# First row tiles transposed by TensorE, feed-forward pieces one weight tile earlier, a fifth staging buffer

**Profile.** One profiled execution on the slowest core, in us unless ns is written; L12 is line 12 of the kernel. 1 busy time (PEld: TensorE's weight loads), 2 busy tenths in 40 slices (PEclk: granted clock), 3 DMA queues, 4 the chain that ended last, 5 costly groups with the idle time before them and its releaser, 6 DMA issues.

```text
span 579.3 us, 8506 instructions; the slowest of 8 cores (574.4 to 579.3 us)
## 1 busy us (share of the span) xinstructions
PE 521.5 (90%) x2972; PEld 243.1 (42%) x2972; DVE 484.6 (84%) x539; ACT 376.2 (65%) x314; POOL 65.8 (11%) x86
## 2 busy tenths in 40 slices
PE   2363367999999999999999999999999999999995
PEld 0323344444444444444444444444444444444442
DVE  6768988999788888888888979797989898979566
ACT  3659869895785858575857676666666666765331
POOL 2011010111010101010101010100101010101000
PEclk9999999999999999999999999999999999999999
DMA  6999982549655554637474655567555555543113
GB/s 172 324 318 171 284 265 74 145 119 255 227 139 208 146 217 131 234 109 222 141 208 156 187 178 182 181 183 182 162 174 163 165 173 182 181 110 110 72 74 145
DMA packets 80971, 102.39 MB, mean 177 GB/s; under 512 B 70306, under 2 KB 70370, under 8 KB 70754
## 3 DMA queue, kind: packets, MB, share of 16 engines
q1 hardware_dynamic: 71680, 51.91, 35.2%
q0 software_dynamic: 6832, 49.29, 22.9%
q10 hardware_dynamic: 2418, 0.66, 0.5%
HBM read 51.53 MB, written 33.55 MB: 147 GB/s over the span
## 4 chain that ended last, share of the span: by engine, by line
PE 72%; DVE 14%; issue 6%; DMA 5%; ACT 2%; DVEq 0%; POOL 0%; ACTq 0%; SPq 0%; POOLq 0%
PE ffnps L628 67%; DVE wstat L373 4%; DMA stg<-Wff 3%; PE zps L610 3%; PE zps L592 2%; DVE stats L395 2%; DMA xT<-v 2%; DVE wT L390 1%; ACT wq L223 1%; DVE zs L452 1%; DVE y L432 1%; DMA wcrS<-Wcr 1%; DVE xn L440 1%; DVE ub L455 0%; DVE v L417 0%
## 5 line engine op out<-in xcount | busy, mean ns | idle before, releaser
L628 PE MATMUL ffnps<-wT,xT 128*128 128x512 f16 x2016 | 446.1, 380 | 0.0
L628 PEld LDWEIGHTS ffnps<-wT,xT 128*128 128x128 f16 x2016 | 193.6, 98 | 241.7 <-issue 15.8
L432 DVE SCALAR_TENSOR_TENSOR y<-ffnps,stats,brep 128x1024 f16<-128x1024 f32 x63 | 80.7, 1281 | 34.1 <-PE ffnps L628 34.0
L269 ACT ACTIVATE zs<-zps,stats 128x1024 f16<-128x1024 f32 x64 | 70.2, 1101 | 59.9 <-PE zps L610 51.6
L238 ACT ACTIVATE q<-ub 128x2048 f32<-128x2048 f32 x32 | 61.0, 1905 | 43.0 <-DVE stats L395 38.8
L254 ACT ACTIVATE xn<-v,stats 128x2048 f16<-128x2048 f16 x32 | 63.8, 1996 | 34.0 <-DVE zs L446 34.0
L455 DVE TENSOR_TENSOR ub<-zs,ub 128x2048 f32<-128x2048 f16 x31 | 71.1, 2293 | 3.2
L395 DVE TENSOR_REDUCE stats<-q 128x1 f32<-128x2048 f32 x32 | 72.8, 2276 | 0.0
L243 ACT ACTIVATE q<-ub,stats 128x2048 f32<-128x2048 f32 x32 | 64.0, 2001 | 2.6
L275 ACT ACTIVATE y<-y 128x2048 f16<-128x2048 f16 x31 | 59.1, 1905 | 1.1 <-DVE y L432 1.1
L578 PE MATMUL tps<-ident,wq 128*128 128x128 f16 x256 | 25.8, 281 | 35.4 <-DVE wq L384 31.3
(11 more groups left out here) (66 smaller groups left out, 202.4 us busy)
## 6 DMA issues: line engine op xcount, KB each, us to landing
ub<-u SPq DMA_DIRECT2D x32, 1024.0 KB, 5.5
out<-ub POOLq DMA_DIRECT2D x31, 1024.0 KB, 4.6
stg<-Wff POOLq DMA_DIRECT2D x16, 1024.0 KB, 11.0
wbrS<-Wbr ACTq DMA_DIRECT2D x1, 512.0 KB, 5.6
ub<-Wcm SPq DMA_DIRECT2D x1, 512.0 KB, 21.7
xT<-v SPq DMA_TRANSPOSE x32, 4.3
out<-ub SPq DMA_DIRECT2D x1, 512.0 KB, 2.7
out<-ub SPq DMA_DIRECT2D x2, 256.0 KB, 2.5
```

The costliest lines, as they stand in the source:

```text
L269: scalar.activation(out=zs[:, c % 2, h * 1024:(h + 1) * 1024], in_=zps[:, (c % 2) * 1024:(c % 2 + 1) * 1024], func=ACT.Identity, scale=st( ...
L432: vector.scalar_tensor_tensor(out=y16[:, c % 2, h * 1024:(h + 1) * 1024], in0=ffnps[:, b * 1024:(b + 1) * 1024], scalar=st(c, XS), in1=bre ...
L628: mm = tensor.matmul(ffnps[:, (2 * b + k) * 512:(2 * b + k + 1) * 512], xT[:, c % NX, t, :], wT[:, t, (2 * h + k) * 512:(2 * h + k + 1) * ...
```

**Timings so far.**

| what | value |
|---|---|
| median of 3 runs | 581.17 us (580.29 to 582.46) |
| the profiled execution | 580.9 us |
| span of its slowest core | 579.3 us (cores: 574.4 to 579.3) |
| TensorE matmul busy | 521.5 us, 90% of the span |
| VectorE busy | 484.6 us, 84% |
| ScalarE busy | 376.2 us, 65% |
| HBM read and written | 51.53 MB and 33.55 MB |

**Computes.**

```python
xn = layernorm(x)                                   # x: 8 x 4096 x 2048
state = xn @ W_b_rank @ W_b_state                   # ranks 64, 256
state = butterfly(state, A_factors)
s = state @ W_c_rank @ W_c_model + D_vec * xn
w_scale = max(abs(weight), axis=1) / 127            # weight: 2048 x 2048
w_q = round(weight / w_scale)
x_scale = max(abs(xn), axis=2) / 127
x_q = round(xn / x_scale)
y = (x_q @ w_q.T) * x_scale * w_scale + bias
out = x + s * silu(y)
```

**Patch.**

- Row tiles 0 and 1 are transposed by TensorE into PSUM (`xtile`, behind weight tiles 6 and 7) and copied to `xT` by ScalarE (`xevict`). The DMA transposes of these two go.
- The feed-forward pieces start behind weight tile 9, are cut otherwise, and reach further: besides (0,0) and (1,0), half of (0,1), 16 matmuls, lies ahead of the first `z3`.
- A fifth staging buffer. Weight loads 3 and 4 wait for row tile 0; row tile 1, `Wcm` and row tile 2 wait for weight tiles 2, 4 and 5.
- `xnorm(0)` and `xnorm(1)` (ScalarE) move to weight tiles 13 and 14; `yhalf(0,0)` to tile 13, `rowmax(3)` ahead of the last rescaling and `scaled(2)` between the last evictions (VectorE). The eviction of `wcm16` moves from tile 5 to 6, `z2evict(0)` from 10 to 9.

```diff
-NS = 4
+NS = 5
...
             sync.wait_ge(w_ld[0], 16)
             uload(0)
+            sync.wait_ge(w_ld[2], 16)
             uload(1)
+            sync.wait_ge(w_ld[4 % NS], ring(4, NS))
             sync.dma_start(out=ub[3][0:64, :], in_=wcm_h).then_inc(wcm_ld, 16)
+            sync.wait_ge(w_ld[5 % NS], ring(5, NS))
             uload(2)
-            transpose(0)
-            transpose(1)
             sync.wait_ge(a_pre, 6)
             uload(3)
+            transpose(2)
             sync.wait_ge(a_wq, NT)
             sync.wait_ge(p_wt, NT)
             uload(4)
-            transpose(2)
             transpose(3)
...
+            def xevict(c):
+                scalar.wait_ge(p_xt, c + 1)
+                scalar.activation(out=xT[:, c, :, :], in_=xps[:, c, :, :],
+                                  func=ACT.Identity).then_inc(a_xt, 1)
...
-                if oc == 5:
+                if oc == 6:
                     evict(6, wcm16[:], ffnps[:])
...
+                if oc == 7:
+                    xevict(0)
+                if oc == 8:
+                    xevict(1)
+                if oc == 9:
                     z2evict(0)
+                if oc == 13:
+                    xnorm(0)
+                if oc == 14:
+                    xnorm(1)
             wevict(NT - 1)
-            xnorm(0)
-            xnorm(1)
...
                 if oc == 10:
+                    rnd(0)
                     rowmax(2)
                 if oc == 11:
-                    rnd(0)
                     rnd(1)
+                if oc == 13:
+                    yhalf(0, 0)
+            rowmax(3)
             wback(NT - 1)
-            yhalf(0, 0)
             wevict(NT - 2)
+            scaled(2)
             wevict(NT - 1)
-            rowmax(3)
-            scaled(2)
+            scaled(3)
             yhalf(1, 0)
-            scaled(3)
...
+            def xtile(c):
+                tensor.wait_ge(d_v, c + 1)
+                for t in range(NT):
+                    mm = tensor.transpose(xps[:, c, t, :], v16[:, c, t * 128:(t + 1) * 128],
+                                          ident16[:])
+                    if t == NT - 1:
+                        mm.then_inc(p_xt, 1)
...
+            tensor.wait_ge(a_pre, 6)
+            xtile(0)
+            wtile(7)
+            xtile(1)
+            wtile(8)
             tensor.wait_ge(a_wbr, 1)
             z2(0)
 
-            wtile(10)
+            wtile(9)
             tensor.wait_ge(d_we, 8)
             tensor.wait_ge(a_we, 8)
-            ffn(0, 0, 0, 5)
+            ffn(0, 0, 0, 6)
+            wtile(10)
+            ffn(0, 0, 6, 12)
             wtile(11)
-            ffn(0, 0, 5, 11)
+            ffn(0, 0, 12, 16)
+            tensor.wait_ge(a_z2, 1)
+            ffn(1, 0, 0, 2)
             wtile(12)
-            ffn(0, 0, 11, 16)
+            ffn(1, 0, 2, 8)
             wtile(13)
-            tensor.wait_ge(a_z2, 1)
-            ffn(1, 0, 0, 5)
+            ffn(1, 0, 8, 14)
             wtile(14)
-            ffn(1, 0, 5, 10)
+            ffn(1, 0, 14, 16)
+            tensor.wait_ge(d_we, 12)
+            tensor.wait_ge(a_we, 12)
+            ffn(0, 1, 0, 8, (0,))
             wtile(15)
-            ffn(1, 0, 10, 16)
+            ffn(0, 1, 8, 16, (0,))
             tensor.wait_ge(d_we, NT)
             tensor.wait_ge(a_we, NT)
             z3(0, 0)
-            ffn(0, 1)
+            ffn(0, 1, 0, 16, (1,))
...
             wload(0)
             wload(1)
             wload(2)
+            gpsimd.wait_ge(u_ld[0], 16)
             wload(3)
+            wload(4)
```

More of the change, by code:

```diff
@@ L51, in build @@
         pes = ExitStack()
-        stg = [pes.enter_context(nc.sbuf_tensor(f"stg{i}", [128, D], F32)) for i in range(NS)]
+        stg = [pes.enter_context(nc.sbuf_tensor(f"stg{i}", [128, D], F32)) for i in range(NS - 1)]
         wq = pes.enter_context(nc.sbuf_tensor("wq", [128, 2, D], F16))
         pes.close()
+        zs = sb("zs", [128, 2, D], F16)
         y16 = sb("y16", [128, 2, D], F16)
-        zs = sb("zs", [128, 2, D], F16)
         xn = sb("xn", [128, 2, D], F16)
@@ L60, in build @@
         ub = [sb(f"ub{i}", [128, D]) for i in range(4)] + [uB4, uB5]
+        stg.append(sb(f"stg{NS - 1}", [128, D]))
         wT = sb("wT", [128, NT, D], F16)
@@ L86, in build @@
         wbrS = sb("wbrS", [128, NT, 64])
+        pps = ExitStack()
+        xps = pps.enter_context(nc.psum_tensor("xps", [128, 2, NT, 128], F16))
+        pps.close()
         ffnps = es.enter_context(nc.psum_tensor("ffnps", [128, D], F32))
@@ L126, in build @@
         a_we = sem("a_we")
+        a_xt = sem("a_xt")
         a_sum = sem("a_sum")
@@ L135, in build @@
         p_wt = sem("p_wt")
+        p_xt = sem("p_xt")
         p_z2 = sem("p_z2")
@@ L151, in build @@
         ybank = lambda c, h: h if c >= 2 else c
+        xring = lambda c: ring(c, NX) - (16 if c % NX < 2 else 0)
         zcount = lambda c, h: 4 * (c // 2) + 2 * h + c % 2 + 1
@@ L297, in _ @@
                     scalar.activation(out=wbr16[:], in_=wbrS[:], func=ACT.Identity).then_inc(a_wbr, 1)
-                if oc == 10:
+                if oc == 7:
[3 more added lines that the diff above has]
+                if oc == 9:
                     z2evict(0)
+                if oc == 13:
+                    xnorm(0)
+                if oc == 14:
+                    xnorm(1)
             wevict(NT - 1)
-            xnorm(0)
-            xnorm(1)
             zevict(0, 0)
@@ L413, in scaled @@
                 if c >= 2:
-                    vector.wait_ge(x_tr[(c - 2) % NX], ring(c - 2, NX))
+                    if c >= 4:
+                        vector.wait_ge(x_tr[(c - 2) % NX], xring(c - 2))
+                    else:
+                        vector.wait_ge(p_xt, c - 1)
                     vector.wait_ge(a_xn, c - 1)
@@ L430, in yhalf @@
                 if c == 0:
-                    vector.wait_ge(a_wq, NT)
+                    vector.wait_ge(a_wq, 12)
                 vector.scalar_tensor_tensor(out=y16[:, c % 2, h * 1024:(h + 1) * 1024],
@@ L581, in wtile @@
                         mm.then_inc(p_wt, 1)
-            def z2(p):
-                for c in (2 * p, 2 * p + 1):
-                    tensor.wait_ge(x_tr[c % NX], ring(c, NX))
+            def xtile(c):
[5 more added lines that the diff above has]
+                        mm.then_inc(p_xt, 1)
+            def z2(p):
+                if p == 0:
+                    tensor.wait_ge(a_xt, 2)
+                else:
+                    for c in (2 * p, 2 * p + 1):
+                        tensor.wait_ge(x_tr[c % NX], xring(c))
                 if p >= 1:
@@ L615, in z3, with ffn @@
                             mm.then_inc(p_z3, 1)
-            def ffn(c, h, t0=0, t1=NT):
+            def ffn(c, h, t0=0, t1=NT, ks=(0, 1)):
                 if t0 == 0:
@@ L626, in ffn @@
                 for t in range(t0, t1):
-                    for k in range(2):
+                    for k in ks:
                         mm = tensor.matmul(ffnps[:, (2 * b + k) * 512:(2 * b + k + 1) * 512],
@@ L636, in _ @@
             wtile(1)
-            wtile(2)
+            for oc in range(2, 4):
+                wtile(oc)
             tensor.wait_ge(a_pre, 5)
@@ L645, in _ @@
                     mm.then_inc(p_pre, 1)
-            for oc in range(3, 10):
-                wtile(oc)
+            wtile(4)
+            wtile(5)
+            wtile(6)
+            tensor.wait_ge(a_pre, 6)
[3 more added lines that the diff above has]
+            wtile(8)
             tensor.wait_ge(a_wbr, 1)
-            tensor.wait_ge(a_pre, 6)
             z2(0)
-            wtile(10)
+            wtile(9)
             tensor.wait_ge(d_we, 8)
             tensor.wait_ge(a_we, 8)
-            ffn(0, 0, 0, 5)
+            ffn(0, 0, 0, 6)
+            wtile(10)
+            ffn(0, 0, 6, 12)
             wtile(11)
-            ffn(0, 0, 5, 11)
+            ffn(0, 0, 12, 16)
+            tensor.wait_ge(a_z2, 1)
+            ffn(1, 0, 0, 2)
             wtile(12)
-            ffn(0, 0, 11, 16)
+            ffn(1, 0, 2, 8)
             wtile(13)
-            tensor.wait_ge(a_z2, 1)
-            ffn(1, 0, 0, 5)
+            ffn(1, 0, 8, 14)
             wtile(14)
-            ffn(1, 0, 5, 10)
+            ffn(1, 0, 14, 16)
+            tensor.wait_ge(d_we, 12)
+            tensor.wait_ge(a_we, 12)
+            ffn(0, 1, 0, 8, (0,))
             wtile(15)
-            ffn(1, 0, 10, 16)
+            ffn(0, 1, 8, 16, (0,))
             tensor.wait_ge(d_we, NT)
```

**Predicted.** With TensorE full after the preparation, the end was bound by when the last weight tile is ready and how much feed-forward work is done by then: 581.2 - 3.5 - 0.7 = 577.0 us, range 572.5 to 581.0.

**After the run.** New time over old: 1.0179, so slower.

| | median, us | ratio to the kernel before (95% interval) |
|---|---|---|
| before | 581.12 | |
| after | 591.54 (591.11 to 592.15, 4 runs) | 1.0179 (1.0162 to 1.0196) |

The change made the kernel slower by 10.4 us. The profiled execution after took 592.15 us, with a span of 590.6 us on its slowest core (before 580.9 and 579.3 us).

What follows compares the result with a forecast made beforehand.

Steps and rivals of the forecast that it cites:

- TensorE has room, so 16 matmuls done early are worth 3.5 us: Feed-forward matmuls moved ahead of the first z3: TensorE has idle time for 16 more there, a gain of 3.5 us.
- About 4 us of the loads' stall go: VectorE's maximum of weight tile 4 waits 3.85 us for its load; with fewer early row loads about 4 us go.
- Tile 15 comes 0.7 us earlier: End of the weight stage: added VectorE and ScalarE work eats most of the loads' gain, leaving about 0.7 us, an estimate.
- counter-case: Weight stage: ScalarE's 7.7 us delay tile 15 by 6.5 us, outweighing 3.5 us: about 584 us; slower by over 0.5%: 0.10.
- the steady stretch: From the end of the preparation on, TensorE is full: 100.00 of 100 us busy, at the full granted clock.
- the sizes: Moved work: 16 matmuls 3.5 us, ScalarE's two evictions about 1.9 us each, VectorE's maximum of row tile 3 about 2.29 us.

**Why the prediction was wrong.**

It forecast 577.0 us; the time is 591.5 us. Two things are the main cause: the last weight tile comes 7.2 us later, where the prediction had 0.7 us earlier; and behind it TensorE waits 6.6 us for a chain that the prediction left out, so that the work done early counts for nothing. Both are read at the second z2, the 64-column product z2 of row tiles 2 and 3. It starts at 125.6 us instead of 115.7 (medians of the eight cores, as are the other figures here where no core is named), 9.9 us later: 7.2 for the last weight tile, less 4.0 as TensorE has only 11.2 us of work from there to the second z2 instead of 15.2, plus the 6.6 us of waiting, which adds up to it within 0.2 us. The matmuls behind it then run 2.5 us longer at a lower clock on the profiled core; the profiled spans differ by 11.3 us.

The chain is this: the load of row tile 4, whose buffer shares its memory with the quantized weight tiles and becomes free with the last of them; ScalarE's moments of that row tile, two passes over it; the second pair of z evictions, with which ScalarE empties the PSUM tile `zps`, and which stand behind the moments in its order; then the second z2, which writes into `zps`.

**"TensorE has room, so 16 matmuls done early are worth 3.5 us": this step failed.** The room was there: without them TensorE idles 1.83 and 1.84 us around the last weight tile. Done early, they are worth nothing. With them put back behind the first z3 the kernel took 591.63 us, and the second z2 started within 0.4 us of the same time (126.0, with them early 125.6), still after a wait of 1.1 to 2.7 us on every core. So in the changed kernel the chain is the longer way with the early work or without it. In the kernel before, the 15.2 us from the start of the last weight tile's transposes to the second z2 were filled with TensorE's work on every core, and the z evictions were done 1.2 us ahead of the second z2: 3.5 us less work would have met the chain there too. The prediction asked whether TensorE had idle time ahead of the last weight tile, and never asked what TensorE would need next once it had less to do behind it.

**The change also made the chain longer.** It put the transpose of row tile 2 ahead of the load of row tile 4 in SyncE's order, so the load is issued 4.4 instead of 1.1 us after the start of the last weight tile's transposes, and it took the two xn (3.88 us), behind which the load was hidden, out of ScalarE's time there. ScalarE then stood idle for 5.76 us until the load landed, and TensorE 6.64 us (profiled core). With the load put ahead of the transpose again the kernel took 588.09 us, 3.5 us less, and the chain from the last weight tile to the second z2 was 13.4 instead of 17.8 us. That is below the 15.2 us of before, and TensorE still waited, since it is through with its own work after 11.2 us. No run put the two xn back, so their part is argued from the rows.

**"About 4 us of the loads' stall go" failed.** VectorE waited 2.22 and 3.85 us for weight tiles 3 and 4 before, and 6.13 us for tile 3 alone after; over all later weight tiles it is 5.95 us before and 5.55 after. The stall moved and did not shrink. What the new load order did cost is another wait: `Wcm`, behind weight tile 4, kept TensorE waiting 4.87 us on the profiled core (before 3.01), and VectorE then waited 2.3 us for TensorE, before not at all. With the early load order of before (no load of a row tile, of `Wcm` or of weight tile 3 held back for another) that wait was gone, the last weight tile came 2.1 us earlier, and the kernel took 589.19 us; with both orders undone, this one and the transpose ahead of row tile 4's load, it took 585.28 us, two costs that nearly add up.

**"Tile 15 comes 0.7 us earlier" failed;** it came 7.2 us later. The prediction listed what the stage takes in, 2.3 us for VectorE and 7.7 us for ScalarE against 4 us from the loads, but worked its 0.7 us out from none of it. 2.1 us of the delay are the load order. The rest is read from VectorE's rows. Two of its operations moved ahead of the last rescaling, 3.8 us, of which the prediction counted one (the maximum of row tile 3, 2.27 us) and overlooked the other (the first half of y, 1.27 us). And its waits for quantizations grew by 2.5 us, to 4.67; 1.38 and 2.20 us of them stand behind ScalarE's two new evictions. Together that is 6.3 us, and with both orders undone the last rescaling was 6.1 us later than before. It is not shown by undoing it: with that maximum moved back, on top of both orders undone, the last tile came only 0.7 us earlier and the time could not be told from 585.28 us, since ScalarE's xn then held the last quantization. The prediction's counter-case, ScalarE's 7.7 us delaying tile 15 by 6.5 us, came near the delay partly by luck, as only 2.5 us of it are waits for ScalarE; and it let the 3.5 us count against it and so stopped at 584 us.

**What held:** the steady stretch, still 100.00 of 100 us busy; and the sizes, 3.5 us for the 16 matmuls, 1.87 and 1.88 us for the two evictions, 2.27 us for the maximum.

**A theory of the study that fell:** that the moments need only stand behind the z evictions. Put there, the second z2 came earlier, but VectorE idled 5.04 us for row tile 4 and the kernel took 596.12 us.

**What stays open:** with both orders undone the kernel is still 3.5 us slower than the one before. Its last weight tile comes 5.4 us later (105.9, before 100.5) and it waits 2.5 us ahead of the second z2, against the 4.0 us of work done early. Which of the moved operations one would have to put back to gain from the early work, no run shows.

**What to carry to other kernels.**

When work is taken from an engine that is always busy, look for the next thing that it must wait for and how much slack that has: here 1.2 us, against 3.5 us of work that was taken away. When a wait goes from one row, sum the waits of the stage: here the stall for weight loads only moved to the tile before. A buffer that shares its memory with an earlier stage starts a chain at that stage's end; its load goes first in its queue, and what hides it on another engine is part of its cost. An operation moved forward into a stage lands on engines that are nearly full there, so count each moved operation on the engine that takes it in.

**What the runs showed of the hardware that was not expected.**

A long gap cost TensorE more than its length. Around the wait ahead of the second z2 it was busy 1.23 of 5 us; then the granted clock is 0.63 and 0.84 of full speed. Read by single microseconds it is 0.50 from 127 to 133 us, with TensorE at work again from 127.86, and 1.00 from 134:

```profile
120.00:125.00 5.00, 1.23 (x6) 0.38 (x4) 0.00 (x0) 3.38 (x3) 0.00 (x0) 1.00 1.31 236
125.00:130.00 5.00, 2.13 (x33) 1.83 (x34) 4.05 (x5) 4.64 (x6) 1.40 (x1) 0.63 0.27 110
130.00:140.00 10.00, 10.00 (x41) 3.96 (x40) 8.39 (x10) 9.53 (x8) 0.23 (x1) 0.84 0.28 55
```

The columns: stretch, length, busy time of TensorE, its weight loads, VectorE, ScalarE and GpSimd, granted clock, DMA share, GB/s. 16 matmuls took 5.30 instead of 3.63 us and the 32 of z2 1.92 instead of 1.08, 2.5 us more beside the gap of 6.64 us itself. Shorter gaps did not always cost this: with both orders undone and the maximum of row tile 3 behind the last evictions, TensorE waited 1.97 and 1.30 us, and the 16 matmuls behind each wait took 3.61 and 3.63 us. The Trainium skill's page "TensorE: Matmul & The Clock Gate", section "Part 1: The HAM clock gate", says that the array runs at one of two levels, 1.2 or 2.4 GHz, by how busy it has been lately; the trace agrees, as 0.63 and 0.84 are means over stretches with 0.50 and 1.00.

A row tile of 1 MB landed 4.8 us after its issue in the kernel before, with nothing else on the core's queues. With the load put ahead again in the changed kernel, ScalarE could start on it 5.4 to 7.9 us after its issue, depending on the core; the DMA transposes were issued 0.9 us behind it. With the early load order as well it was 5.7 to 7.6 us, the transposes again 0.9 us behind; and with the maximum of row tile 3 moved back on top of that, which put the transposes 5.1 us behind the load, 4.8 to 6.1 us. So the transposes most likely slow the load; no run changed them alone.
